# Loads of the first stage split and reordered, with filler work on TensorE and ScalarE

**Profile.** The page is one execution under the profiler, slowest core; times in us unless marked ns, Lnnn a source line. Parts: engine busy times, 40 slices in busy tenths (PEclk is TensorE's granted clock), DMA queues, the critical chain, the costliest instruction groups (busy, mean ns, idle before and its releaser), DMA issues. The chain is left out here.

```text
span 610.0 us, 16519 instructions
## 1 busy us (share of the span) xinstructions
PE 535.0 (88%) x7254; PEld 406.4 (67%) x7254; DVE 445.4 (73%) x866; ACT 263.3 (43%) x478; POOL 115.9 (19%) x102
## 2 busy tenths in 40 slices
PE   4787889989998999989888988699999997998993
PEld 2454567767776767677664444488878876787883
DVE  0987676795779577867566799991876868768774
ACT  1775563453344334424345446334323243464441
POOL 1000560053006200611102022222560001010000
PEclk9989789999999999998999999899999997999997
DMA  6700450052005200422254201151000000001002
GB/s 194 245 2 1 126 188 3 3 174 71 4 4 174 71 4 4 143 68 72 72 170 120 64 0 35 35 204 56 0 1 0 2 2 0 1 1 35 27 8 69
DMA packets 26534, 37.47 MB, mean 61 GB/s; under 512 B 4641, under 2 KB 13602, under 8 KB 26463
## 3 DMA queue, kind: packets, MB, share of 16 engines
q1 hardware_dynamic: 26463, 36.42, 18.8%
HBM read 34.31 MB, written 2.10 MB: 60 GB/s over the span
## 5 line engine op out<-in xcount | busy, mean ns | idle before, releaser
L315 DVE SCALAR_TENSOR_TENSOR arena<-bank,conv_w,arena 128x511 f32<-128x511 f32 (+2 forms) x72 | 53.2, 746 | 18.6 <-ACT arena L474 13.9
L1542 POOL COPY arena<-v_win 128x256 f32<-128x256 f32 x32 | 20.2, 660 | 166.1 <-PE bank L794 166.1
L1840 PE MATMUL bank<-v_win,arena 128*128 128x256 f32 x192 | 44.4, 380 | 0.0
L2090 ACT COPY arena<-bank 128x512 f32<-128x512 f32 x40 | 23.1, 585 | 46.6 <-PE bank L1840 28.6
L1209 ACT COPY arena<-bank 128x512 f32<-128x512 f32 x40 | 21.7, 590 | 46.8 <-PE bank L920 46.8
L794 PE MATMUL bank<-arena 128*32 128x128 f32 x512 | 35.7, 409 | 4.8 <-ACT arena L1159 3.1
L1840 PEld LDWEIGHTS bank<-v_win,arena 128*128 128x128 f32 x192 | 36.2, 190 | 5.4 <-issue 0.4
L1164 ACT COPY arena<-bank 128x256 f32<-128x256 f32 x32 | 19.4, 607 | 42.1 <-PE bank L811 42.1
L707 PE MATMUL bank<-arena 128*128 128x512 f32 x64 | 30.8, 602 | 1.4 <-PEq L710 0.9
L905 PE MATMUL bank<-arena 64*64 64x32 f32 x1280 | 25.0, 225 | 7.8 <-DVE arena L1431 2.7
L1818 PE MATMUL bank<-v_win,arena 128*128 128x256 f32 x112 | 27.5, 404 | 4.5 <-DVE arena L2378 4.5
(11 more groups left out here) (289 smaller groups left out, 1386.7 us busy)
## 6 DMA issues: line engine op xcount, KB each, us to landing
arena<-in_toep_w SPq DMA_DIRECT2D x32, 256.0 KB, 3.0
arena<-in_toep_l SPq DMA_DIRECT2D x32, 256.0 KB, 3.8
arena<-in_xT SPq DMA_DIRECT2D x12, 512.0 KB, 4.8
arena<-in_x SPq DMA_DIRECT2D x4, 512.0 KB, 4.2
out<-arena SPq DMA_DIRECT2D x4, 512.0 KB, 2.9
arena<-in_ctx SPq DMA_DIRECT2D x3, 512.0 KB, 4.2
qkv_w<-in_qkv_wT SPq DMA_DIRECT2D x1, 768.0 KB, 5.4
v_win<-in_w_gateT SPq DMA_DIRECT2D x1, 768.0 KB, 6.3
```

Source lines behind the costliest of these rows:

```text
L315: return nc.vector.scalar_tensor_tensor(out=acc[:, j:L], in0=src[:, 0:L - j], scalar=conv_w[:, m, CONV_K - 1 - j:CONV_K - j], in1=acc[:, j:L],
L1542: g.tensor_copy(A2["v_piece"][:, n % 2, :, :].rearrange("p c (t two) -> p t two c", two=2), v_win[:, :, :, n * PIECE:(n + 1) * PIECE].rear ...
L1840: i = mm(oo, src[:, k, f * P:(f + 1) * P], w[:, k, :], start=(k == 0), stop=(k == KT - 1 and f > 0))
L2090: nc.scalar.copy(dst(i), bank[RING_FIRST + n % RING].rearrange("p (t c) -> p t c", c=dst(i).shape[-1]))\
```

**Old kernel.**

| what | value |
| --- | --- |
| median time | 613.42 us |
| the profiled execution's own time | 611.76 us |
| its span | 610.0 us |
| TensorE busy | 535.0 us (88%) |
| VectorE busy | 445.4 us (73%) |
| ScalarE busy | 263.3 us (43%) |
| GpSimd busy | 115.9 us (19%) |
| first matmul starts | 7.87 us |
| table loads of ScalarE in the first stage | at 11.73 and 18.97 us, 1.28 us each |
| first tap of VectorE | 13.87 us |
| mean granted clock of TensorE | 0.966 |

**Task.**

```python
v = silu(dwconv_causal(hidden @ v_w.T, convv_w))    # 4 taps, 256 channels
short = fir(v, fir_s)                               # 3 taps
# _stats(short), _stats(v) go into the gate
x = layernorm(x + attn(x)); x = layernorm(x + xattn(x, ctx)); x = layernorm(x + ffn(x))
```

**Modification.** The weight load is split: the value third (256 KB) is issued by ScalarE's own queue at the start, and the key and query thirds (512 KB) by SyncE after the rows of batch 2. The taps are loaded second and the rows of batch 1 third; the identity and the short filter come after them. Each engine waits for what it uses. The rows of batch 2 are issued ahead of the key weights and of the small loads, those of batch 3 after the small loads. TensorE does 20 multiplications of 64 x 64 zeros by 64 x 64 zeros (the padding columns of the value tiles) before it waits for its inputs. ScalarE takes one SiLU of constants before its first copy; its result is overwritten later in the program.

```diff
--- before.py
+++ after.py
@@ -44,6 +44,7 @@
 BIG = 3.0e38
 COLS = 32
 PADS = 15
+WARM = 20
 
 
 def shape_constants():
@@ -255,6 +256,9 @@
         half_exp = sb("half_exp", [P, 2, 16])
 
         first_loaded = Signal(ctx.enter_context(nc.semaphore("first_loaded")), 0)
+        v_w_in = Signal(ctx.enter_context(nc.semaphore("v_w_in")), 0)
+        taps_in = Signal(ctx.enter_context(nc.semaphore("taps_in")), 0)
+        kq_w_in = Signal(ctx.enter_context(nc.semaphore("kq_w_in")), 0)
         dc_loaded = Signal(ctx.enter_context(nc.semaphore("dc_loaded")), 0)
         late_loaded = Signal(ctx.enter_context(nc.semaphore("late_loaded")), 0)
         g1x_in = Signal(ctx.enter_context(nc.semaphore("g1x_in")), 0)
@@ -332,14 +336,16 @@
 
 
                 load_xT(0)
-                sp.dma_start(qkv_w[:], dr["qkv_wT"].rearrange("(k p) n -> p k n", p=P)).then_inc(first_loaded.sem, 16)
-                sp.dma_start(conv_w[:], dr["conv_w"].rearrange("(m p) j -> p m j", p=P)).then_inc(first_loaded.sem, 16)
+                sp.dma_start(conv_w[:], dr["conv_w"].rearrange("(m p) j -> p m j", p=P)).then_inc(taps_in.sem, 16)
+                load_xT(1)
+                sp.dma_start(ident[:], dr["c_ident"]).then_inc(first_loaded.sem, 16)
                 sp.dma_start(short_w[:], dr["fir_s"].rearrange("(k p) j -> p k j", p=P)).then_inc(first_loaded.sem, 16)
-                sp.dma_start(ident[:], dr["c_ident"]).then_inc(first_loaded.sem, 16)
-                load_xT(1)
                 for n in const:
                     if n != "ident":
                         load(const[n][:], dr["c_" + n])
+                sp.wait_ge(s1["proj"].sem, s1["proj"].at(0, 2))
+                load_xT(2)
+                sp.dma_start(qkv_w[:, :, 0:2 * D], dr["qkv_wT"].rearrange("(k p) n -> p k n", p=P)[:, :, 0:2 * D]).then_inc(kq_w_in.sem, 16)
 
                 sp.wait_ge(s1["pads"].sem, PADS)
                 load(g1s_w[0:60, :], dr["g1s_wT"])
@@ -354,9 +360,8 @@
                 load(xo_b[:], dr["xo_b"].partition_broadcast(P))
                 load(g2_bias[:], dr["g2_b"].partition_broadcast(P))
                 load(gate_par[:, :, :].rearrange("p a h -> p (a h)"), dr["gate_par"].partition_broadcast(P))
-                for b in range(2, B):
-                    sp.wait_ge(s1["proj"].sem, s1["proj"].at(b - 2, 2))
-                    load_xT(b)
+                sp.wait_ge(s1["proj"].sem, s1["proj"].at(1, 2))
+                load_xT(3)
                 load_keys_xT(sp, 0)
                 for n in range(TOEP_BUFS):
                     load_toep(sp, n)
@@ -428,6 +433,7 @@
 
                     if m == 0:
                         pe.wait_ge(s2["xT_in"].sem, 16)
+                        pe.wait_ge(kq_w_in.sem, 16)
                         pe.wait_ge(s1["conv"].sem, s1["conv"].at(B - 1, 6))
                     elif m == 3:
                         pe.wait_ge(s2["conv"].sem, 3)
@@ -436,10 +442,14 @@
                                              start=(k == 0), stop=(k == KT - 1))
                     i.then_inc(s2["proj"].sem, 1)
 
-                pe.wait_ge(first_loaded.sem, 16 * 4)
-                pe.wait_ge(s1["pads"].sem, PADS)
+                pe.wait_ge(s1["pads"].sem, 2)
+                for _ in range(WARM):
+                    nc.tensor.matmul(bank[7][0:DK, 0:DK], vT[0][:, 0, 0:DK], vT[0][:, 1, 0:DK], start=True, stop=True)
+                pe.wait_ge(v_w_in.sem, 16)
                 for n in range(5):
                     project(n)
+                pe.wait_ge(first_loaded.sem, 16 * 2)
+                pe.wait_ge(s1["pads"].sem, PADS)
                 turn_v(0)
                 project(5)
                 turn_v(1)
@@ -463,7 +473,10 @@
             @block.scalar
             def _(act):
                 a = nc.scalar.activation
-                act.wait_ge(first_loaded.sem, 16 * 4)
+                act.dma_start(qkv_w[:, :, 2 * D:3 * D], dr["qkv_wT"].rearrange("(k p) n -> p k n", p=P)[:, :, 2 * D:3 * D]).then_inc(v_w_in.sem, 16)
+                act.wait_ge(s1["pads"].sem, PADS)
+                a(inv_temp[:], half_exp[:, 0, 0:H], ACT.Silu)
+                act.wait_ge(taps_in.sem, 16)
 
                 def taps_last(b):
 
@@ -558,7 +571,7 @@
             @block.vector
             def _(dve):
                 v = nc.vector
-                dve.wait_ge(first_loaded.sem, 16 * 4)
+                dve.wait_ge(taps_in.sem, 16)
                 dve.wait_ge(s1["pads"].sem, PADS)
 
                 def conv(b):
@@ -590,6 +603,8 @@
                 for b in (0, 2):
                     conv(b)
                     conv(b + 1)
+                    if b == 0:
+                        dve.wait_ge(first_loaded.sem, 16 * 2)
                     short_conv(b)
                     short_conv(b + 1)
                 for m in range(4):
```

**Predicted.** The prediction took VectorE to bound the kernel at the change: loads there at 5.6 us, plus 2.0 to the copy and 0.84 to the first tap, gave 8.5, 5.4 us earlier; 613.4 - 5.4 = 608.0 us, range 605.0 to 611.3.

**Effect.** Faster: a run takes 1.1% less time than it did.

The changed kernel takes 605.84 us (median of 4 runs, 603.82 to 607.23) beside 612.63 us for the kernel before. The ratio is 0.9885, 95% interval 0.9848 to 0.9922: 1.15% less, 7.1 us of 612.63, and between 4.8 and 9.3 us by the interval. The profiled execution took 606.12 us with a span of 604.3 us, 5.7 us less than the 610.0 of before.

A forecast was written before the change was run, and what follows sets the result against it.

The forecast's parts named there:

- VectorE bounds the first stage, so its first tap counts: At the change VectorE, 9.64 us busy of 10 between 20 and 30 us, bounds the kernel; its first tap's start counts.
- The first tap 5.4 us earlier: VectorE's first tap, at 13.87 us before, was to start at 8.5, 0.84 us after ScalarE's first copy at 7.6.
- the forecast 5.6: Inputs of the first projection: a row load issued near 0.73 us, landing in an estimated 4.9, so there at 5.6.
- From the first projection to the copy: First projection to ScalarE's first copy: 2.0 us, if the multiplications leave TensorE fast and the SiLU has brought the table.
- Before VectorE wants them near 24 us: Third rows, asked for at about 9 us, were to land within 6.5, before VectorE wants them near 24.
- The fourth rows have slack: Fourth rows, loaded after the small loads, were to have one or two us of slack.
- The end moves as the first stage does: The stages behind are a serial chain, so the end was to move by the same 5.4 us, to 608.0.

**Why the prediction was right in its size, and where it was wrong.**

The forecast was 608.0 us, 5.4 us less, with 605.0 to 611.3 as the range; measured were 605.84 us. The direction and the range held, and the forecast gain of 5.4 us lies inside the measured interval (4.8 to 9.3 us). A change within 1% had been given 0.60 and a gain above 1% 0.34; the measured 1.15% lies just on the second side, and its interval (0.78 to 1.52%) holds both.

**The main cause.** The gain comes from VectorE starting sooner (its first tap, the first work it has, at 9.16 instead of 13.87 us) while the third rows, those of batch 2, also arrive sooner (the fifth projection, TensorE's first on them, at 14.11 instead of 20.47 us). The earlier start alone is not kept. With only the two fillers (the multiplications of zeros on TensorE and the early SiLU on ScalarE) the first tap came 2.0 us sooner and the time stayed (614.51 against 613.47 us, ratio 1.0014). With the third rows' load moved as well it was 608.42 against 613.96 us (0.9924). With the whole change, but the third rows' load behind the key weights and the small loads, it was 617.96 against 613.96 us (1.0047), where the change as made has 0.9885. The third rows' load moved by itself was not run. In the kernel before VectorE has no idle time ahead of batch 1's short filter that it could give back.

**VectorE bounds the first stage, so its first tap counts: right, but not enough.** It is busy 9.64 us of 10 between 20 and 30 us in both kernels. The lead of 4.71 us at the first tap is 5.12 us at the second stage's first matmul and 5.7 us at the end of the profiled execution. In the last part of the stage VectorE waits for the copies of TensorE's key projections (1.13 and 1.81 us in the changed kernel, 1.08 and 1.81 before), so TensorE counts there as well.

**The first tap 5.4 us earlier: measured 4.71 us.** The value weights and rows were there at 5.85 us instead of the forecast 5.6. From the first projection to the copy it took 2.47 us instead of 2.0, since its first pair of matmuls still ran at the slow rate. That the twenty multiplications left TensorE nearly fast was in part luck: with the same multiplications it took 3.88 us in the kernel that differs only by the late load of the third rows. The early SiLU took the table load of 1.28 us out of the way: without it the load stood ahead of the first copy, at 8.27 us, and the tap came at 10.41 us. The Trainium skill's page "ScalarE: Activation LUTs", section "Table sets: the hidden batching unit", says that cheap functions are in every table set; this trace agrees for the copy, as the changed kernel loads a table once, at 1.24 us, and then runs copies and SiLUs without another in the stage, where the kernel before loaded at 11.73 and again at 18.97.

**"Before VectorE wants them near 24 us": wrong.** This was the step that failed. The forecast took the third rows as needed only when VectorE works on batch 2, but they hold up VectorE long before that, through the program order of two other engines. TensorE turns batch 0 to token order only after its fifth projection, ScalarE copies the turned values out before it takes the SiLU of batch 1, and VectorE's short filter of batch 1 needs that SiLU. The four steps in the kernel before:

```profile
20.47 1.98 PE L376 MATMUL bank<-arena,qkv_w 128*128 128x512 f32 x4 [2.24 <-DMA arena<-in_xT]
...
22.92 1.07 ACT L495 COPY v_win<-bank 128x512 f32<-128x512 f32 x2 [1.51 <-PE bank L389]
...
25.23 1.15 ACT L480 ACTIVATE arena<-arena 128x512 f32<-128x512 f32 x2
...
26.71 0.48 DVE L584 TENSOR_SCALAR arena<-arena,short_w 128x512 f32<-128x512 f32 x1
```

The SiLU ends at 26.38 and VectorE begins at 26.71: 0.33 us of slack. In the changed kernel it is ready for batch 1 at 22.00:

```profile
18.86 1.16 ACT L493 ACTIVATE arena<-arena 128x512 f32<-128x512 f32 x2
...
22.00 0.48 DVE L597 TENSOR_SCALAR arena<-arena,short_w 128x512 f32<-128x512 f32 x1
```

With the same 5.9 us from projection to the SiLU's end (26.38 - 20.47) the rows had to be there by 22.00 - 5.9 = 16.1 us. They came at 14.11, 2.0 us in time. The change was right in placing that load first, but the forecast's reasoning did not ask for it: by that reasoning the load could have stood behind the small ones, and there it costs 1.6% (1.0047 against 0.9885). That the forecast held all the same is luck in this step.

**The fourth rows have slack: right.** TensorE waited for them until 24.09 us, and VectorE went on without a gap to 34.93 us. ScalarE's copy of their first block starts at 28.56 us, the tap can follow 0.84 us later, and VectorE comes to it at about 30.4: 1.0 us of slack, where one or two were forecast.

**The end moves as the first stage does: right, but only to a microsecond or more.** From the second stage's first matmul to the end of the span it took 548.2 us in the profile of the kernel before and 547.7 in that of the changed one. With the fillers alone, with the fillers and the third rows' load, and with the third rows' load late it took 548.6, 548.6 and 548.8 us. So the loss with the late load (that matmul at 69.73 us) and the gain with the load moved (58.07 us) both lie in the first stage. Without the multiplications it took 549.1 us, without the early SiLU 550.5, and with the loads alone 551.7, up to 4 us more than in the changed kernel in stages where these kernels do not differ. The stretches of lower granted clock lie elsewhere in each profile, so a microsecond more or less isn't told from single profiles.

**What one filler is worth** stays open. Without the multiplications the kernel took 607.99 us and without the early SiLU 607.29 us, against 605.84 with both, with ratios of 0.9893, 0.9895 and 0.9885 whose intervals overlap almost wholly.

**What to carry to other kernels.**

When the start of the busiest engine is brought forward, list for every load what stands behind it in the program order of each engine, not only who reads it: here the rows of batch 2 held up batch 1 through a projection, a turn and a copy, and the slack was 0.33 us. Here a gain at the start was kept only when that load came forward with it. A load that must come early goes ahead of the many small ones in its queue, and in this kernel the engine fillers brought nothing measurable before that (ratio 1.0014). The other remedy, to put the turns of batch 0 ahead of the fifth projection in TensorE's program, was not run.

**What the runs showed that was not expected.**

- The same twenty multiplications left TensorE at different rates. From first real matmul to the end of the first projection it took 2.09, 2.47 and 3.88 us in three kernels where the gap behind the multiplications was 0.3 to 0.6 us, and 3.54 to 3.86 us in those without them. In the one with 3.88 us the weight loads were 0.34 us long until 9.69 us, and 0.19 from 10.48. The Trainium skill's page "TensorE: Matmul & The Clock Gate", section "Part 1: The HAM clock gate", says that the number of slow matmuls at the start varies from run to run; these three traces, one for each kernel, agree with it, and what decides it here was not tried.
- With the fillers alone TensorE began its first projection fast, after 2.45 us without work, and fell to half rate inside it: weight loads of 0.19 us at 8.54 and 0.34 us at 9.00. With the fillers and the third rows' load moved it did the same after 2.29 us without work (0.19 us at 8.80, 0.34 us at 9.40), and the granted clock from 9 to 12 us was 0.51.
- A 512 KB row load reached TensorE 4.1 us after its issue when it stood ahead of the small loads (9.97 to 14.11), 6.1 us when it stood behind them (14.36 to 20.46), and 8.0 us when more large loads were issued right behind it as well (18.17 to 26.18). In the first four microseconds after the issue the DMA engines moved 212 GB/s in the first case (10 to 14 us), 57 in the second (14 to 18) and 42 in the third (18 to 22).
- Without a change in them, later stretches ran at different granted clocks from kernel to kernel, as 0.78 against 1.00 between 90 and 100 us and 0.97 against 0.90 between 250 and 300 us.
